# Thirteen matmuls of 256 columns on constants per image in an attention kernel

### Which function is being tuned?

```python
h = _L0_tok_ref(x, tok_gamma, tok_beta, tok_W, tok_b)       # 32 x 49 x 192
h = concatenate([h, txt], axis=1)                           # 32 x 81 x 192
h = h + _L0_attn_ref(_layernorm(h), attn_w_qkv, attn_w_proj, attn_b_proj)
h = h + _L0_ffn_ref(_layernorm(h), ...)                     # attention, then experts

def _L0_attn_ref(x, w_qkv, w_proj, b_proj):                 # 12 heads of 16
    q, k, v = split(einsum('bnc,dc->bnd', x, w_qkv))
    attn = softmax(einsum('bhnd,bhmd->bhnm', q, k) * scale)
    out = einsum('bhnm,bhmd->bhnd', attn, v)
    return einsum('bnc,dc->bnd', out, w_proj) + b_proj
```

### What does the change do?

A constant tile `dense` of ones is set up by GpSimd. `keep_busy(bank, count)` multiplies 128 of its columns by 256 others into a PSUM bank, `count` times; nobody reads the result, and the matmuls that follow write over the bank. It is called at six places of a step: with 2 before the scores, before q and k, before the projection, before the raw scores and before the first head of probabilities times values, and with 3 after the last head. At four of the places the waits are ordered anew, so that the wait for the bank stands ahead of the filler and the wait for the operands behind it; the wait for `v_ready` stands now ahead of the projection.

```diff
--- before.py
+++ after.py
@@ -57,7 +57,7 @@
 EARLY = IMAGES - 4
 ATTN_LOADS = 16 * (3 * BLOCKS + 1)
 EPS = 1e-5
-CONSTS = 6
+CONSTS = 7
 ROUTE_LOADS = 8
 SLOTS = 4
 W1_SIZE = 2 * CHUNKS * HIDDEN
@@ -92,6 +92,7 @@
         minus_one = sb("minus_one", [128, 1])
         eps = sb("eps", [128, 1])
         tick = sb("tick", [1, 1])
+        dense = sb("dense", [128, 128 + 256], F16)
 
 
         gain = sb("gain", [KC, SHIFTS * CENTER_CHUNKS + 2])
@@ -508,6 +509,7 @@
             nc.gpsimd.memset(half[:, :], -0.5).then_inc(consts, 1)
             nc.gpsimd.memset(tick[:, :], 0.0).then_inc(ticked, 1)
             nc.gpsimd.memset(minus_one[:, :], -1.0).then_inc(consts, 1)
+            nc.gpsimd.memset(dense[:, :], 1.0).then_inc(consts, 1)
             nc.gpsimd.memset(eps[:, :], EPS).then_inc(consts, 1)
             pool.wait_ge(ident_zero, 1)
             nc.gpsimd.affine_select(out=ident[:, :], in_=ident[:, :], compare_op=ALU.not_equal, fill=1.0,
@@ -1221,7 +1223,7 @@
         @block.tensor
         def _(pe):
             pe.wait_ge(small_in, 48)
-            pe.wait_ge(consts, 5)
+            pe.wait_ge(consts, 6)
 
             def embed(k, p, known):
                 pe.wait_ge(pixT_in[p], 8 * (k - p) + 16)
@@ -1258,6 +1260,10 @@
 
 
             parts = [(w, x, c) for c in range(CHUNKS) for w in range(2) for x in range(2 - w)]
+
+            def keep_busy(bank, count):
+                for _ in range(count):
+                    pe.matmul(bank[:, 0:256], dense[:, 0:128], dense[:, 128:384], start=True, stop=True)
 
             def step(block, n, p, known):
                 base = block * IMAGES
@@ -1275,6 +1281,7 @@
                                             ident[0:SEQ, 0:SEQ])
                     last.then_inc(aT_ps, 1)
                 if runs(known, 1):
+                    keep_busy(ps_s[:, 0], 2)
                     pe.wait_ge(qm_ready, n + base)
                     for g, r in heads():
                         of_head = slice(SLOT * r, SLOT * (r + 1))
@@ -1293,9 +1300,10 @@
                                             ident[0:SEQ, 0:SEQ])
                     last.then_inc(oT_ps, 1)
                 if runs(known, 0):
-                    pe.wait_ge(aT_ready, n + base + 1)
                     if known is None or known + base >= 2:
                         pe.wait_ge(o_ready, n + base - 1)
+                    keep_busy(ps_q, 2)
+                    pe.wait_ge(aT_ready, n + base + 1)
                     for a in range(2):
                         for g in range(GROUPS):
                             for i, (w, x, c) in enumerate(parts):
@@ -1303,6 +1311,10 @@
                                                  w_qk16[:, block, w, c, a, g, :], aT[:, p, x, c, :],
                                                  start=(i == 0), stop=(i == len(parts) - 1))
                     last.then_inc(qk_ps, 1)
+                if runs(known, 0):
+                    if known is None or known + base >= 1:
+                        pe.wait_ge(v_ready, n + base)
+                    keep_busy(ps_v, 2)
                 if runs(known, 2):
                     pe.wait_ge(oT_ready, n + base - 1)
                     for i, (x, w, c) in enumerate(parts):
@@ -1311,16 +1323,15 @@
                                          start=(i == 0), stop=(i == len(parts) - 1))
                     last.then_inc(pr_ps, 1)
                 if runs(known, 0):
-                    if known is None or known + base >= 1:
-                        pe.wait_ge(v_ready, n + base)
                     for i, (x, w, c) in enumerate(parts):
                         last = pe.matmul(ps_v[0:SEQ, 0:DIM], aT[:, p, x, c, :], w_v16[:, block, w, c, :],
                                          start=(i == 0), stop=(i == len(parts) - 1))
                     last.then_inc(v_ps, 1)
                 if runs(known, 0):
-                    pe.wait_ge(qk_ready, n + base + 1)
                     if known is None or known + base >= 1:
                         pe.wait_ge(p_ready, n + base)
+                    keep_busy(ps_s[:, 0], 2)
+                    pe.wait_ge(qk_ready, n + base + 1)
                     for g, r in heads():
                         last = pe.matmul(ps_s[0:SEQ, r, g * SEQ:(g + 1) * SEQ],
                                          hi[SLOT * r:SLOT * r + HEAD, p, 0, g, :],
@@ -1349,13 +1360,13 @@
                     if not runs(known, 1):
                         continue
                     if j == 0:
-                        pe.wait_ge(p_lo_ready, n + base)
-                        pe.wait_ge(v_ready, n + base)
-
                         if known is None or known < IMAGES:
                             pe.wait_ge(parts_ready, n + base + 1)
                         else:
                             pe.wait_ge(parts_ready, base + IMAGES)
+                        keep_busy(ps_q, 2)
+                        pe.wait_ge(p_lo_ready, n + base)
+                        pe.wait_ge(v_ready, n + base)
                     h = ROWS * g + r
 
                     pe.matmul(ps_q[0:SEQ, h * AV:(h + 1) * AV], p_hi[:, q, r, g, :], values[:, q, h, :],
@@ -1364,6 +1375,8 @@
                                      values[:, q, h, 0:HEAD + 1], start=False, stop=True)
                 if runs(known, 1):
                     last.then_inc(av_ps, 1)
+                if runs(known, 0):
+                    keep_busy(ps_s[:, 0], 3)
 
                 if block and runs(known, 3):
                     pe.wait_ge(tT_ready, n - 2)
```

### What did one profiled run look like?

How to read it: one execution, slowest core, us unless ns; L and a number is a source line. 1 busy time by engine, 2 the same in 40 slices (tenths; PEclk the granted TensorE clock), 3 DMA queues, 4 the chain that set the end, 5 groups by cost and what they waited for, 6 DMA issues and landing times.

```text
span 1093.5 us, 29046 instructions
## 1 busy us (share of the span) xinstructions
PE 875.4 (80%) x10136; PEld 782.5 (72%) x10137; DVE 719.3 (66%) x2288; ACT 471.1 (43%) x916; POOL 498.2 (46%) x820
## 2 busy tenths in 40 slices
PE   0678398787869999478898888888883499999994
PEld 0667387677768888467787777877773399999993
DVE  5456666766776666357788887888877265655652
ACT  0114144434443333145555555555553155555552
POOL 4942234333343333724564655546556034344443
PEclk9879655555555555555555555555555599999997
DMA  8546201121110000000010000001002323333332
GB/s 207 147 138 172 83 1 45 43 87 43 43 51 0 0 0 1 1 2 2 11 32 9 13 10 27 14 9 31 11 11 76 95 38 53 52 53 54 51 55 26
DMA packets 29358, 49.13 MB, mean 45 GB/s; under 512 B 5495, under 2 KB 22426, under 8 KB 29282
## 3 DMA queue, kind: packets, MB, share of 16 engines
q1 hardware_dynamic: 16344, 35.05, 11.3%
q0 software_dynamic: 11136, 9.55, 6.3%
q10 hardware_dynamic: 1834, 3.95, 1.4%
HBM read 33.81 MB, written 13.50 MB: 43 GB/s over the span
## 4 chain that ended last, share of the span: by engine, by line
PE 37%; issue 23%; POOL 19%; DVE 10%; DMA 6%; ACT 2%; SPq 1%; POOLq 1%; DVEq 0%; ACTq 0%
PE ps_s L1421 10%; POOL p_lo L594 9%; PE ps_q L1302 6%; PE ps_q L1436 4%; PE ps_o L1436 3%; DMA pixT<-in_pixT 3%; POOL routed L653 3%; PE ps_q L1231 2%; DVE mpad L1067 2%; PE ps_o L1310 2%; PE ps_v L1317 2%; PE ps_a L1346 1%; POOL rstd_s L628 1%; POOL stream L637 1%; DMA w_center<-in_w_center 1%
## 5 line engine op out<-in xcount | busy, mean ns | idle before, releaser
L594 POOL TENSOR_TENSOR p_lo<-probs,p_hi 81x243 f16<-81x243 f32 x256 | 164.7, 674 | 187.3 <-ACT probs L754 186.2
L1302 PE MATMUL ps_q<-aT,w_qk 96*128 96x81 f16 x2304 | 169.4, 271 | 40.5 <-DVE aT L1010 26.3
L1302 PEld LDWEIGHTS ps_q<-aT,w_qk 96*128 96x128 f16 x2304 | 158.2, 145 | 53.1 <-DVE aT L1010 30.4
L1421 PE MATMUL ps_s<-xs,w 97*128 97x256 f16 (+1 forms) x1008 | 120.4, 279 | 6.8 <-DVE xs L1186 4.8
L1361 PE MATMUL ps_q<-values,p_hi 81*81 81x33 f16 x768 | 110.7, 224 | 8.0 <-POOL p_lo L594 4.2
L1421 PEld LDWEIGHTS ps_s<-xs,w 97*128 (+1 forms) x1008 | 99.5, 100 | 23.4 <-issue 8.8
L1361 PEld LDWEIGHTS ps_q<-values,p_hi 81*81 81x81 f16 x768 | 106.0, 174 | 12.9 <-issue 5.5
L1363 PE MATMUL ps_q<-values,p_lo 81*81 81x17 f16 x768 | 108.6, 212 | 0.0
L1363 PEld LDWEIGHTS ps_q<-values,p_lo 81*81 81x81 f16 x768 | 103.6, 175 | 0.0
L1190 DVE TENSOR_TENSOR hs<-h,hs 128x512 f16<-128x512 f32 x84 | 55.4, 685 | 64.2 <-ACT hs L816 64.2
L668 POOL DMA_INDIRECT out<-ys,picked x56 | 87.0, 1553 | 17.7 <-issue 17.1
(11 more groups left out here) (223 smaller groups left out, 2009.8 us busy)
## 6 DMA issues: line engine op xcount, KB each, us to landing
w_whole<-in_e SPq DMA_DIRECT2D x16, 576.0 KB
pix<-in_pix SPq DMA_DIRECT2D x16, 367.5 KB
pixT<-in_pixT SPq DMA_DIRECT2D x16, 367.5 KB, 4.6
picked<-routed SPq DMA_DIRECT2D x28, 194.0 KB, 2.4
w_center<-in_w_center SPq DMA_DIRECT2D x5, 576.0 KB, 11.9
out<-stream SPq DMA_DIRECT2D x4, 486.0 KB
routed<-padding SPq DMA_DIRECT2D x9, 194.0 KB, 5.3
w_qk<-in_qk ACTq DMA_DIRECT2D x2, 576.0 KB
```

The costliest lines, as they stand in the source:

```text
L594: last = tt(p_lo[:, p, r], probs[:, r], p_hi[:, p, r], ALU.subtract)
L1302: last = pe.matmul(ps_q[:, (a * GROUPS + g) * SEQ:(a * GROUPS + g + 1) * SEQ], w_qk16[:, block, w, c, a, g, :], aT[:, p, x, c, :], start=( ...
L1421: last = pe.matmul(bank[:, m * WIDE:(m + 1) * WIDE], w1[0:k, bass.ds(first + at, 128)], xs[0:k, p, x, c, :], start=(i == 0), stop=(i == le ...
```

### How fast was the old version?

| Measure | Before |
|---|---|
| time, median of 3 runs | 1095.91 us |
| profiled execution: time, span | 1095.36 us, 1093.5 us |
| TensorE (PE) busy | 875.4 us, 80% |
| VectorE (DVE) busy | 719.3 us, 66% |
| ScalarE (ACT) busy | 471.1 us, 43% |
| GpSimd (POOL) busy | 498.2 us, 46% |
| mean granted TensorE clock | 0.663 |

### What was predicted before the run?

The prediction took TensorE at its lower clock to bind the attention. An image 1.1 us shorter, over 64 images, gives about 70 us (1026 us); about 50 us was expected, hence 1045 us, range 1005 to 1150.

### Faster or slower?

The edit cost 2.4% of the run time.

The kernel became slower: 1122.57 us (median of 4 runs, 1117.41 to 1126.28) beside 1095.38 us (median of 4, 1091.46 to 1099.83). The ratio is 1.0244, 95% interval 1.0186 to 1.0301.

What follows compares the result with a forecast made beforehand.

Steps and rivals of the forecast that it cites:

- TensorE binds the attention at its lower clock: Attention: TensorE limits the time at 1.2 GHz (granted clock 0.50), busy 9.31 us of 10.
- A filler is 0.22 us at 1.2 GHz, thirteen are 2.8 us: Attention, clock staying low: fillers exceed idle time, adding some 1.5 us times 64, about 1190 us; slower by over 1%: chance 0.35.
- At the higher clock an image takes 8.0 us: Attention at 2.4 GHz: ScalarE and VectorE pace an image, estimated at 8.0 us from a period of 9.08 us.
- The higher clock holds for most of the stretch: Attention: the clock is up mostly, not always, so about 50 us are gained of about 70 us possible.
- The gain of 1.1 us holds for all 64 images: Attention, both blocks: 1.1 us less per image over 64 images, about 70 us, or 1026 us with the higher clock throughout.
- VectorE limits the second block to a gain of about 10%: Second block: VectorE is busy 8.69 us of 10, so little over 10% can be gained.

### Why was the prediction wrong?

The main cause: thirteen fillers lift the clock for a part of the attention only, and for the rest of it they are extra work on the engine that binds. Images of the first block without a piece of the experts' weights to split took 11.02 us where the clock stayed at 1.2 GHz, 7.74 us at 2.4 GHz, and 9.11 us before. In the profiled execution the higher clock held for 38% of the time of 16 images of the first block, 42% of its last 11 and 34% of 26 in the second block (granted clock 0.69, 0.71 and 0.67); some 58% was needed to break even in the 11, by an estimate on a straight line between the images at either level. With the fillers taken out and the new order of waits kept, the kernel took 1097.88 us against 1094.23 (ratio 1.002, 0.9991 to 1.0049), so the fillers are the cost and the waits are not. In the first block the images at either level show the cause; of the 26 in the second none stood at one level throughout, and there the cause is in part inferred, from a rival that fell (last point of the list). The measured time lies inside the forecast's range, 1005 to 1150 us, because that range reached past the time before, and not because the images gained what was forecast.

- **TensorE binds the attention at its lower clock.** Right in the first block: busy 8.72 of 9.11 us per steady image before, and 11.02 of 11.02 with the fillers at 0.50.
- **A filler is 0.22 us at 1.2 GHz, thirteen are 2.8 us, of which some 1.5 us would come through if the clock stayed low, 1190 us in all.** The mechanism was right; 1.91 us per image came through where the clock stayed low. The kernel came out far below 1190 us because the clock was up for a third of the time or more.
- **At the higher clock an image takes 8.0 us, since ScalarE and VectorE then pace it.** Right for the steady images of the first block: 7.74 us with 13 fillers, 7.97 us with 26, in which the maximum waited for TensorE 0.7 us in all over 11 images, against 4.5 us over 9 before. The sum as written does not give 8.0, though: a period of 9.08 us, less both waits (0.95 and 0.49 us), less 0.8 us of halved matmuls, plus 0.5 us of fillers, is some 7.3 us, and 8.0 comes out only if half of the waits stay. Measured, the part from probs to the end of the maximum fell by 1.08 us to 4.41, and the rest of the period by 0.26 us to 3.33, as forecast (3.6 less 0.8 plus 0.5).
- **The higher clock holds for most of the stretch, so that 50 of 70 us are gained.** This step failed, and it decided the sign: it held for 34 to 42% of the time. Its sum also names no cost of the fillers while the clock is low. At the prediction's own prices, 1.1 us gained or 1.5 us lost per image, a gain of 50 us needs the higher clock in some 88% of the 64 images (an estimate). The expectation rested on the embedding, where the clock stood at 1.00 with TensorE busy 8.34 us of 10. Busy time does not tell whether the clock will rise: after the change TensorE was busy for all of twenty microseconds on end, and the clock stayed at 0.50. In these two windows of the changed kernel TensorE's busy time stands behind the window's length of 10.00, and the clock is the third number from the end:

```profile
310.00:320.00 10.00, 10.00 (x117) 8.60 (x115) 5.97 (x20) 2.94 (x6) 1.18 (x5) 0.50 0.34 109
320.00:330.00 10.00, 10.00 (x118) 8.53 (x115) 6.12 (x17) 4.84 (x7) 3.55 (x8) 0.50 0.00 0
```

  With 26 fillers the clock stood at 1.00 through 11 steady images and each took 7.97 us, 1.14 us less than before. For these images the forecast for a held clock was sound, and what was missing was the held clock. The Trainium skill, "TensorE: Matmul & The Clock Gate", section "What's actually happening", says that "the default state is throttled, and activity releases the throttle". The trace agrees in that more fillers raised the granted clock (0.663, 0.754 and 0.867 over the span with none, 13 and 26), and adds that TensorE's busy share in the records was not a measure of that activity here.
- **The gain of 1.1 us holds for all 64 images.** This failed too. With 26 fillers and a granted clock of 0.89, the 16 images during which VectorE splits the experts' weights still took 11.13 us, against 10.80 before: eight of them fell to 8.00 us, and the eight in which the split (3.03 us) stands ahead of an operand of TensorE took 13.65 to 15.01 us, with up to 4.0 us of waiting at a time. The second block took 12.71 us per image against 11.39, though its clock stood at 0.81.
- **VectorE limits the second block to a gain of about 10%.** The limit was seen, and its price was too small. VectorE and GpSimd get in each other's way there: a cast on VectorE of 0.17 us takes 2.5 us beside GpSimd's four subtractions that make the low float16 part of the probabilities. With this burst of 2.45 us cut to one subtraction, the doubled fillers went from 12.71 to 10.60 us per image and the kernel to 1062.72 us, 18 us under the kernel before with the same cut (1080.96). With 13 fillers the cut changed nothing for the better (1126.13 us, and 1122.57 without it), so that this is a limit behind the clock, and not the cause of the measured loss.

What stays open: what sets how long the higher clock lasts. Moving eleven fillers among the narrow matmuls of probabilities times values, as 24 of 116 columns, brought the clock down to 0.54 and 0.57 in the long stretches, and the kernel to 1170.81 us in one run; this shows that the place, the shape or the number matters, and not which of them. The share also differs between executions: the same code of the first block had 0.69 and 0.71 in its two stretches in one execution, and 0.59 and 0.78 in another, in which only the second block's code was changed.

### What carries over to other kernels?

Work added to lift a clock is paid at the low clock until the clock is up: measure an image at either level, work out the share of high clock that breaks even (some 58% in the steady images here), and read the granted clock per stretch, not the busy share. If the share falls short, a half measure is worse than none: 13 fillers gave 1122.57 us, and none 1097.88. And look up first what will pace each stage at the higher clock, for that limits what a lifted clock buys: the doubled fillers held it in the first block's steady images (7.97 us for 9.11) and the kernel still came out at 1119.13 us, as TensorE waited for VectorE elsewhere.

### What did the runs show of the hardware?

- A busy TensorE did not get the higher clock: 10.00 us busy of 10, twice in a row, at 0.50. With 26 fillers the clock stood at 1.00 where TensorE was busy 86.41 of 87.71 us.
- A cast of 162 elements on VectorE took 0.17 us alone and 2.53 us when it began 0.05 us ahead of four subtractions on GpSimd, and it ended with them (653.82 and 653.79 us). Where one began 0.03 us behind the first of them, in the kernel before (650.69 and 650.66 us), it took 0.64 us. With one subtraction in place of four, the longest took 1.06 us. The Trainium skill, "SBUF — State Buffer", section "Who interferes with whom", says of casts and some other VectorE instructions that they can contend with GpSimd for a shared pair of ports, which the one that issues first holds for its whole instruction while the other waits. The trace agrees that one waits in full, but the cast sat through four instructions, though by the trace it had begun first. GpSimd's times in the trace are rough, so the order within 0.05 us is not certain.
- The clock did not stay up by itself: in an image of 7.74 us at 1.00 TensorE was busy 6.44 us, or 83%; the clock then fell, and the next image took 10.29 us at 0.67. What made it fall is not shown: in the embedding of the same kernel TensorE was busy 8.32 us of 10, as large a share, at 1.00.
